# The mixer's pair loop reordered in a decoder kernel on one core

**Profile.** The page is one execution under the profiler, slowest core; times in us unless marked ns, Lnnn a source line. Parts: engine busy times, 40 slices in busy tenths (PEclk is TensorE's granted clock), DMA queues, the critical chain, the costliest instruction groups (busy, mean ns, idle before and its releaser), DMA issues. The chain is left out here.

```text
span 2806.5 us, 50979 instructions
## 1 busy us (share of the span) xinstructions
PE 2571.3 (92%) x18708; PEld 1602.8 (57%) x18708; DVE 2151.9 (77%) x3976; ACT 1811.7 (65%) x2814; POOL 1089.2 (39%) x1243
## 2 busy tenths in 40 slices
PE   7988999999999999999999999648999999999974
PEld 4555555555555555555555555337666766766742
DVE  7788777778778778778778877545888878878875
ACT  6776576576577576567567667263777767767753
POOL 1222233233233232233233234202666656656654
PEclk9999999999999999999999999769999999999997
DMA  6642332331232332142243232070000000000000
GB/s 192 180 154 85 106 117 88 105 117 68 107 117 94 106 118 95 60 151 85 73 139 102 73 124 84 31 271 16 9 28 21 17 28 20 16 28 20 16 12 15
DMA packets 86689, 230.73 MB, mean 82 GB/s; under 512 B 9120, under 2 KB 34848, under 8 KB 77344
## 3 DMA queue, kind: packets, MB, share of 16 engines
q1 hardware_dynamic: 86432, 227.37, 24.2%
HBM read 197.46 MB, written 29.88 MB: 81 GB/s over the span
## 5 line engine op out<-in xcount | busy, mean ns | idle before, releaser
L805 DVE SCALAR_TENSOR_TENSOR m_xbc<-m_raw,m_cw,m_xbc 128x512 f32<-128x512 f32 x960 | 803.0, 845 | 254.1 <-ACT m_xbc L614 235.6
L160 PE MATMUL m_pj<-m_xs,m_wp 128*128 128x512 f16 x1536 | 589.6, 384 | 3.7 <-DVE m_wp L788 2.6
L161 PE MATMUL m_pj<-m_xs,m_wp 128*128 128x512 f16 x1536 | 587.8, 383 | 0.0
L162 PE MATMUL m_pj<-m_xs,m_wp 128*128 128x512 f16 x1536 | 587.2, 382 | 0.0
L305 POOL COPY m_tails<-m_raw 128x3 f32<-128x3 f32 x320 | 108.9, 340 | 746.9 <-ACT m_xbc L614 746.8
L619 ACT ACTIVATE m_xbc<-m_xbc 128x512 f32<-128x512 f32 x320 | 201.5, 630 | 225.5 <-DVE m_xbc L805 224.8
L613 ACT ACTIVATE m_raw<-m_pj 128x512 f32<-128x512 f32 x320 | 188.7, 590 | 158.4 <-PE m_pj L162 158.3
L162 PEld LDWEIGHTS m_pj<-m_xs,m_wp 128*128 128x128 f16 x1536 | 151.5, 99 | 185.3 <-issue 7.1
L160 PEld LDWEIGHTS m_pj<-m_xs,m_wp 128*128 128x128 f16 x1536 | 154.3, 100 | 172.6 <-issue 29.5
L614 ACT ACTIVATE m_xbc<-m_pj,m_cb,m_cw 128x512 f32<-128x512 f32 x320 | 247.0, 772 | 0.0
L161 PEld LDWEIGHTS m_pj<-m_xs,m_wp 128*128 128x128 f16 x1536 | 151.5, 99 | 148.5 <-issue 5.4
(11 more groups left out here) (246 smaller groups left out, 5869.8 us busy)
## 6 DMA issues: line engine op xcount, KB each, us to landing
m_wp<-parts SPq DMA_DIRECT2D x56, 1536.0 KB, 7.3
m_cumB<-cums SPq DMA_DIRECT2D x64, 512.0 KB, 3.8
m_ecB<-ecums SPq DMA_DIRECT2D x128, 128.0 KB, 3.1
parts<-m_wp SPq DMA_DIRECT2D x8, 1536.0 KB, 6.2
m_xin<-in_x SPq DMA_DIRECT2D x8, 1024.0 KB, 10.7
m_xr<-in_x SPq DMA_DIRECT2D x8, 1024.0 KB, 7.3
x<-m_xr SPq DMA_DIRECT2D x32, 256.0 KB, 2.0
a_big<-x SPq DMA_DIRECT2D x32, 256.0 KB, 2.7
```

What stands on the lines that cost most here:

```text
L160: eng.matmul(out, ahi(k), bhi(k), start=(k == 0), stop=False)
L161: eng.matmul(out, ahi(k), blo(k), start=False, stop=False)
L162: mm = eng.matmul(out, alo(k), bhi(k), start=False, stop=(k == n - 1))
L805: dve.scalar_tensor_tensor(out=acc, in0=raw[t % 2][:, k:k + T], scalar=cw[:, ch:ch + 1, k], in1=acc, op0=ALU.mult, op1=ALU.add).then_inc(S ...
```

**Old kernel.**

- median of 3 runs: 2810.91 us (2809.17 to 2811.68)
- the profiled execution: 2808.29 us, span 2806.5 us
- TensorE / VectorE / ScalarE / GpSimd busy in the span: 92% / 77% / 65% / 39%
- mean granted TensorE clock: 0.966

**Reference program.**

```python
# mixer (x: 2 x 2048 x 512), H = 16 heads of 64, G = 128, chunks of 128 rows
zxbcdt = rmsnorm(x) @ in_proj_w.T;  z, xbc, dt_raw = split(zxbcdt)
xbc = silu(conv_b + sum(xp[:, k:k + L, :] * conv_w[:, k] for k in range(4)))   # causal convolution
xh, B, C = split(xbc);  dt = softplus(dt_raw + dt_bias);  cum = cumsum(dt * A)  # inside a chunk
scores = (C @ B.T) * exp(cum_t - cum_s) * mask * dt
Y_intra = scores @ X                               # the inner product
S = (B * exp(cum_last - cum) * dt).T @ X;  carry = exp(cum_last) * carry + S    # over the chunks
Y_inter = (C * exp(cum)) @ carry_before            # the carried product
y = rmsnorm((Y_intra + Y_inter + D * X) * silu(z)) @ out_proj_w.T
x1 = layernorm(2 * x + y)
# then, untouched by the change: cross attention with a layer norm, and a quantised FFN with a layer norm
```

**Modification.**

- ScalarE: the evacuation of the next pair's first tile stands ahead of the decay, the decay is made head by head, and the second evacuation stands between its halves (in pair 0 ahead of them).
- TensorE: the carried product stands right behind the inner one, no longer behind the fifth projection. The four output groups of the block before stand behind the fifth projection of pair 0, in one stretch, in other banks.
- The next block: the input is squared at the end of pair two instead of five, scaled in pair four, transposed and evacuated in pairs four and five (into the score banks), its low halves are made in pairs five and six, the dt product and the first three dt steps come at the end of pair six, the rest of the dt chain in pair seven, the sums behind the fifth projection of pair seven, in the score banks.
- VectorE: the second tile's convolution stands behind the first `weigh`, the third tile's wholly ahead of `inner`, the fourth's between `inner` and `carried`. The weight cuts of the first block stand elsewhere in the pair.
- The sums' transposed table is made twice, so that VectorE and ScalarE read it from two banks; the semaphores for the tables and the weights are split in two.

```diff
+def turned(blk, k):
+return sc[k % 2] if blk or k < 2 else tp[k % 2]
+made = [sc[0], sc[1], psY, sc[0]]
...
             head(n, 1)
+        select(it)
         gate_power(blk - 1)
         if more:
             tail(n, 1)
             head(n, 2)
-        select(it)
     else:
         if more:
             tail(n, 0)
             head(n, 1)
-            if j == PAIRS - 2 and blk + 1 < NBLK:
+            if j == 3 and blk + 1 < NBLK:
                 input_power(blk + 1)
             tail(n, 1)
...
     split_matmul(pe, pj[t % 2][:, :], lambda k: wp[slot][:, t, 0, k, :], lambda k: wp[slot][:, t, 1, k, :],
                  lambda k: x[:, 0, k, :], lambda k: x[:, 1, k, :], KD).then_inc(S["pj_full"], 1)
-def turn_input(blk):
+def turn_input(blk, k):
     pe.wait_ge(S["x_scaled"], blk * NC + NC)
-    after(pe, "h", blk * PAIRS * 8 - 8)
-    after(pe, "g", blk * PAIRS * 2 - 2)
-    after(pe, "b_evac", blk * PAIRS * 2 - 2)
-    for k in range(KD):
-        for c in range(NC):
-            tr = pe.transpose(turned[k][:, c * P:(c + 1) * P], xin[:, c, k * P:(k + 1) * P], ident[:, :])
...
                           lambda k: wdt[:, 0, k, :], lambda k: wdt[:, 1, k, :], KD)
     mm.then_inc(S["dt_full"], 1)
 def sums(blk):
     pe.wait_ge(S["dt_chain"], blk * CHAIN + CHAIN)
-    after(pe, "yst", blk * PAIRS * 2 - 2)
     n = H * NC
-    pe.matmul(psI[:, 0:n], tri[:, :], tabs["a"][:, :], start=True, stop=True)
-    pe.matmul(psI[:, n:2 * n], sfx[:, :], tabs["a"][:, :], start=True, stop=True)
-    pe.matmul(psI[:, 2 * n:3 * n], ones[:, :], tabs["a"][:, :], start=True, stop=True)
-    pe.matmul(psI[0:n, 256:256 + P], tabs["a"][:, :], tri[:, :], start=True, stop=True).then_inc(S["tab_full"], 1)
+    pe.matmul(sc[0][:, 0:n], tri[:, :], tabs["a"][:, :], start=True, stop=True)
+    pe.matmul(sc[0][0:n, 256:256 + P], tabs["a"][:, :], tri[:, :], start=True, stop=True).then_inc(S["tab_full"], 1)
+    pe.matmul(sc[1][:, n:2 * n], sfx[:, :], tabs["a"][:, :], start=True, stop=True)
+    pe.matmul(sc[1][:, 2 * n:3 * n], ones[:, :], tabs["a"][:, :], start=True, stop=True)
+    pe.matmul(sc[1][0:n, 256:256 + P], tabs["a"][:, :], tri[:, :], start=True, stop=True).then_inc(S["tab_full"], 1)
 def sum_squares(blk):
...
     pe.wait_ge(S["y_lo"], blk * NC + c + 1)
-    if c == 0:
-        pe.wait_ge(S["yst"], (blk + 1) * PAIRS * 2 - 1)
-        if blk == 0:
-            pe.wait_ge(S["lo_cut"], PAIRS * FILLS + 2 * KD)
-    if c == 1:
-        pe.wait_ge(S["g"], (blk + 1) * PAIRS * 2 + (2 if blk + 1 < NBLK else 0))
+    if c == 0 and blk == 0:
+        pe.wait_ge(S["lo_cut"], PAIRS * FILLS + 2 * KD)
+    if c == 2:
+        pe.wait_ge(S["yst"], (blk + 1) * PAIRS * 2 + (1 if blk + 1 < NBLK else -1))
     if c == 3:
-        pe.wait_ge(S["ln_a"], blk * NC + 2)
+        pe.wait_ge(S["ln_a"], blk * NC + 1)
     part = slice(c * P, (c + 1) * P)
     split_matmul(pe, made[c][:, :], lambda k: yhi[:, k, part], lambda k: ylo[:, k, part],
                  lambda k: wohi[:, k, :], lambda k: wolo[:, k, :], KI).then_inc(S["o_full"], 1)
 pe.wait_ge(S["const_set"], 8)
-turn_input(0)
+for k in range(KD):
+    turn_input(0, k)
 dt_product(0)
 for t in range(3):
     project(0, t)
...
     pe.wait_ge(S["silu"], it * TILES + 1)
     after(pe, "b_evac", it * 2)
-    if j == PAIRS - 1 and next_too or it == 0:
-        pe.wait_ge(S["x_lo"], (it + 1) // PAIRS * KD + KD)
+    if j == 1 and blk:
+        pe.wait_ge(S["y_scaled"], blk * NC)
     turn(0, tp[0], "xT")
     pe.wait_ge(S["silu"], it * TILES + 2)
     after(pe, "h", it * 8)
...
     pe.wait_ge(S["scaled"], it * 2 + 2)
     pe.wait_ge(S["silu"], it * TILES + 3)
     turn(2, tp[0], "b1T")
-    if j == PAIRS - 1 and next_too:
-        dt_product(blk + 1)
     if more:
         project(it + 1, 1)
     if ends:
         sum_squares(blk - 1)
     pe.wait_ge(S["silu"], it * TILES + 5)
     after(pe, "g", it * 2)
-    if ends:
-        after(pe, "ln_a", blk * NC - NC)
+    if j == 0:
+        pe.wait_ge(S["tab_read"], blk * 2 + 2)
+        pe.wait_ge(S["tab_exp"], blk * 3 + 3)
     if j == 1 and blk:
         pe.wait_ge(S["ln_a"], blk * NC)
+    if j in (5, 6) and next_too:
+        pe.wait_ge(S["x_lo"], (blk + 1) * KD + 2 * (j - 4))
+    if j == 7 and next_too:
+        pe.wait_ge(S["dt_chain"], (blk + 1) * CHAIN + 1)
     for h in range(2):
         for c in range(NC):
             mm = pe.matmul(sc[h][:, c * P:(c + 1) * P], feat(1 + h, c), feat(3 + h, c), start=True, stop=True)
...
     if more:
         project(it + 1, 2)
         project(it + 1, 3)
-    if ends:
-        output(blk - 1, 0)
-        output(blk - 1, 1)
-    if j == PAIRS - 1 and next_too:
-        sums(blk + 1)
     pe.wait_ge(S["g"], it * 2 + 2)
-    after(pe, "yst", it * 2 - 1)
-    if ends:
-        pe.wait_ge(S["ln_a"], (blk - 1) * NC + 1)
-    if j == PAIRS - 1 and next_too or it == 0:
-        pe.wait_ge(S["dt_chain"], (it + 1) // PAIRS * CHAIN + CHAIN)
+    after(pe, "yst", it * 2)
     for c in range(NC):
         for h in range(2):
             mm = pe.matmul(psY[h * HD:(h + 1) * HD, c * P:(c + 1) * P], xdt[:, c * P + h * HD:c * P + (h + 1) * HD],
                            GM[:, h, c * P:(c + 1) * P], start=True, stop=True)
     mm.then_inc(S["y_full"], 1)
-    if j == PAIRS - 2 and next_too:
-        turn_input(blk + 1)
-    if more:
-        project(it + 1, 4)
-    if ends:
-        output(blk - 1, 2)
-        output(blk - 1, 3)
     pe.wait_ge(S["h"], it * 8 + 6)
     pe.wait_ge(S["hc0"], it + 1)
-    after(pe, "yst", it * 2)
-    if j == PAIRS - 1 and next_too or it == 0:
-        pe.wait_ge(S["tab_read"], (it + 1) // PAIRS * 2 + 2)
-        pe.wait_ge(S["tab_exp"], (it + 1) // PAIRS * 3 + 3)
-    if ends:
-        pe.wait_ge(S["y_scaled"], blk * NC)
     for c in range(NC):
         for h in range(2):
             mm = pe.matmul(psI[h * HD:(h + 1) * HD, c * P:(c + 1) * P], hc[:, c, h * HD:(h + 1) * HD], feat(3 + h, c),
                            start=True, stop=True)
     mm.then_inc(S["yi_full"], 1)
+    if j in (4, 5) and next_too:
+        turn_input(blk + 1, 2 * (j - 4))
+        turn_input(blk + 1, 2 * (j - 4) + 1)
+    if j == 6 and next_too:
+        dt_product(blk + 1)
+    if more:
+        project(it + 1, 4)
+    if j == 7 and next_too:
+        sums(blk + 1)
+    if ends:
+        for c in range(NC):
+            output(blk - 1, c)
     if more:
         project(it + 1, 5)
...
-def decay(it):
+def decay(it, h):
     act.wait_ge(S["masked"], it + 1)
     act.wait_ge(S["tab_read"], it // PAIRS * 2 + 2)
-    after(act, "g", it * 2)
-    for h in range(2):
-        for c in range(NC):
-            ins = act.activation(dec[:, h, c * P:(c + 1) * P], cumB[:, h, c * P:(c + 1) * P], ACT.Exp, bias=column("ncum", it, h, c))
+    after(act, "g", it * 2 - 1 + h)
+    for c in range(NC):
+        ins = act.activation(dec[:, h, c * P:(c + 1) * P], cumB[:, h, c * P:(c + 1) * P], ACT.Exp, bias=column("ncum", it, h, c))
     ins.then_inc(S["exp"], 1)
...
-    act.wait_ge(S["tab_full"], blk + 1)
-    after(act, "cum_out", blk * 32)
+    act.wait_ge(S["tab_full"], blk * 2 + 2)
+    after(act, "ecum_out", blk * 16)
     after(act, "w_set", blk)
-    act.activation(ecumT[:, :], psI[0:H * NC, 256:256 + P], ACT.Exp).then_inc(S["tab_exp"], 1)
     for n, dst in enumerate((tabs["ws"][:, :], both["dl"][:, blk % 2, :])):
-        act.activation(dst, psI[:, (n + 1) * H * NC:(n + 2) * H * NC], ACT.Exp).then_inc(S["tab_exp"], 1)
+        act.activation(dst, sc[1][:, (n + 1) * H * NC:(n + 2) * H * NC], ACT.Exp).then_inc(S["tab_exp"], 1)
+    act.activation(ecumT[:, :], sc[1][0:H * NC, 256:256 + P], ACT.Exp).then_inc(S["tab_exp"], 1)
 input_squares(0)
...
     turned_back(it, 0)
     if ends:
         square(it - 1)
-    elif j < PAIRS - 1:
-        decay(it)
-    if more:
-        evac(n, 0)
-    turned_back(it, 1)
-    if more:
-        evac(n, 1)
-    if ends:
-        decay(it)
-    elif j == PAIRS - 1:
-        decay(it)
-        if next_too:
-            exp_u(blk + 1)
-    if more:
-        silu(n, 0)
     if cut:
         cut_high(cut, 0)
         cut_high(cut, 1)
+    if more:
+        evac(n, 0)
+    turned_back(it, 1)
+    if j == PAIRS - 1 and next_too:
+        exp_u(blk + 1)
+    if ends:
+        if more:
+            evac(n, 1)
+        decay(it, 0)
+    else:
+        decay(it, 0)
+        if more:
+            evac(n, 1)
+    decay(it, 1)
+    if more:
+        silu(n, 0)
     if ends:
         y_high(blk - 1, 0)
     elif it:
         square(it - 1)
+    if cut:
+        cut_high(cut, 2)
     if more:
         evac(n, 2)
+        silu(n, 1)
+    if cut:
+        cut_high(cut, 3)
+        cut_high(cut, 4)
+    if more:
+        evac(n, 3)
     if ends:
         y_high(blk - 1, 1)
     if more:
-        silu(n, 1)
-    if cut:
-        cut_high(cut, 2)
-        cut_high(cut, 3)
-    if more:
-        evac(n, 3)
         silu(n, 2)
     if cut:
-        cut_high(cut, 4)
         cut_high(cut, 5)
     elif it < PAIRS:
         for k in range(KD):
```

(178 more changed lines are left out.)

24 lines of the change are left out of this document (7 added, 17 removed).

**Forecast.** TensorE was taken as the bound, with idle time to win at the block ends. 37 (three waits) + 5 (output groups) - 7 (new waits) + 5 (first block) = 40 us less, so 2770 us, range 2748 to 2798.

**Outcome.** Change in run time: -2.8%.

The changed kernel takes 2731.95 us (median of 4 runs, 2730.89 to 2733.71) against 2810.27 us: a ratio of 0.9718, 95% interval 0.9706 to 0.9731, so 78 us less.

The account below looks back on a forecast made before the run.

Parts of the forecast that it names:

- The direction and the bound: Whole kernel: TensorE bounds where the change acts, only its idle time can be won; faster by over 0.2%: 0.85.
- three waits of 5.3 us together: Block ends: TensorE's waits for the last dt step, sums' reading and scaled x all go, 37 us over seven.
- a fourth: Output groups at block ends: their wait for the low halves of y goes, 5 us over the seven.
- this term: Seven block ends: 37 us from three waits, plus 5 us from the output groups, less 7 us for new waits.
- The new waits of 1 us a block end: Block ends: four output groups in one stretch bring new waits, 1 us each, 7 us given back.
- The four waits that were counted: Block ends: last dt step, sums' reading, scaled x (5.3 us each block end together); low halves of y (5 us in all).
- the earlier dt chain and the later sums: Block ends: dt product one pair earlier and sums behind the fifth projection, with earlier transposes, remove three waits, 37 us.
- That an ordinary pair had nothing to win: Between block ends: whole 10 us slices show no TensorE idle, so the forecast counted no gain there.
- That the first block would gain 5 us: First block: TensorE waits 17.0 us for xw, of which 5 us were counted as won.
- VectorE's weight cuts only change places there: First block: moving VectorE's weight cuts was taken as only a reordering, beside a 5 us gain.
- The other side: All 64 pairs: moved carried product and second evacuation cost 1 us each, giving 2835 us; chance of slower 0.10.

**Why the prediction was too small.**

**The direction and the bound were right.** TensorE bounds the mixer, and the change could only win its idle time. The kernel went from 2810.27 to 2731.95 us, 78 us less, where 40 us less (2770 us, at best 2748) had been predicted. Behind the first block no idle is left in the rows: busy 250.00 of 250 us in the stretch from 860 us, where it was 241.12.

**The main cause is the seven block ends, worth about 69 of the 78 us.** The prediction put them at 35 us net: three waits of 5.3 us together (for the end of the dt chain, for the sums' bank to be read, for the scaled x), 5 us in all for a fourth, less 7 us for new ones. The four intervals of a block end took 126.0 us in one block before and 115.9 us after, 0.9 us of which only moved: 9.1 us, and 9 to 11 us in the others. With the two edits inside the pairs made alone in the kernel before, the block ends kept their length and the kernel took 2797.86 us, 12 us less than before; with these two edits undone in the changed kernel it took 2750.73 us, still 61 us below the 2811.58 us of the kernel before in that round.

**The step that failed is the size of this term: 5.0 us net a block end, where 9.1 us were won.** In the fourth block, from start to start:

- The new waits of 1 us a block end did not come. The four output groups in one stretch take 20.7 us, 96 products at 0.216 us, with no gap. This is 1.0 us.
- Three waits were left out of the sum: for the weighed scores in pair six (0.75 us), for the low halves of the next input in pair seven (0.46 us) and for the transposed-back B (0.58 us). This is 1.8 us.
- The four waits that were counted, 6.0 us a block end by their rows, were 2.70, 2.10, 1.37 and 0.86 us, 7.0 us, since the rows understate each gap, as a matmul's end is modelled: 2.53 us in the row was 2.68 us between starts, 1.94 was 2.09. This is 1.0 us.
- A rest of 0.3 us lies in the products themselves.

Seven times 9.1 us is 64 us. The other 5 to 6 us are the first block's end, which won 11 us, and three block ends before in which the granted clock fell to 0.50 behind a wait (the rows show 0.50 in four places between 355 and 1610 us); after, it stayed at 1.00 in that stretch. The prediction had no term for the clock.

**Which part of the change did it at the sums.** The prediction named the earlier dt chain and the later sums together. With the sums alone put back ahead of the inner product, the kernel took 2742.93 us, 11 us more than 2731.95, and TensorE waited 1.5 us at each block end again for the last step of the chain. So the earlier start was not enough; the later place, behind inner product, carried product and a projection, was needed too. It is worth 11 of the 69 us; the other moves together brought the rest.

**That an ordinary pair had nothing to win was wrong.** The prediction read slices with 10.00 of 10 us busy as full. A pair took 23.1 us and takes 22.4 us. Some two thirds of the difference, 0.45 us, is a wait for the transposed-back B, which ScalarE made behind 3.7 us of table load and decay: the state products started 2.12 us after the scores instead of 1.78 and then took 0.1 us longer, and the row showed 0.17 us of idle. With the evacuation and this B put ahead of the decay in the kernel before, it took 2801.25 us, 10 us less. The carried product's place saves 0.26 us a pair in the products, but alone it left the time at 2813.64 us, ratio 1.0004 (0.9995 to 1.0014), since TensorE just waited longer for B (10.8 us instead of 5.2). With both edits in the kernel before, a wait for the scaled x took most of it, and a pair took 22.6 us; it reached 22.4 us only in the changed kernel. In the changed kernel the pair order is worth 19 us, in the kernel before 12 us: other waits took the rest there. The Trainium skill (Perfetto Trace Analysis, Identifying the Most-Contended Engine) warns of this reading: TensorE's matmul occupancy is no good measure of how near it is to its limit, and it names the weight loads' busy share, next to the rate of floating-point work, instead. The traces agree in direction: in the stretch from 860 us matmul busy rose by 4%, from 241.12 to 250.00 us, weight loads' busy by 7%, from 142.06 to 151.59 us, and a block got 5.5% shorter, from 218.3 to 206.4 us.

**That the first block would gain 5 us was wrong.** Its first five intervals went from 133.9 to 145.6 us. "VectorE's weight cuts only change places there" was the step that failed: on VectorE the third tile's cut now stood ahead of the weighing and waited for ScalarE's half of it, 28.3 us in five pairs, and TensorE waited 16.3 us for the weighed scores. With this one cut moved behind the weighings, the kernel took 2712.5 us, some 19 us less than the changed one, and the five intervals took 126.9 us, 7 us less than before. Some 10 of the 19 us are TensorE's waits; up to 9 us, an estimate, are the granted clock, which rose from 0.92 to 0.98 in this stretch (before: 0.95). The cut's place cost a fifth of what the rest of the change won.

**The other side did not come true.** The strongest case against the change was a new wait of 1 us in each of the 64 pairs. The carried product right behind the inner one never waited for the carry's steps in the stretch from 355 to 1610 us.

**What stays open.** The waits for the scaled x, for the sums' bank, for the weighed scores and for the low halves were not put back one by one in the changed kernel; that they are gone is read from its trace. Why the clock fell behind some waits and not behind the same waits in other blocks is not known, and neither is how much the first block's clock cost by itself.

**What to carry to other kernels.**

Where a pipelined engine is the bound, measure its loop from start to start and compare that with the sum of its products' spacings; here the wait rows came out below the idle time that they stand for, and the longest few below that. A wait that goes is not yet won, though: where an engine's products or a wait got shorter in the kernel before, other waits grew (for the weighed scores from 3.6 to 7.6 us, for B from 5.2 to 10.8). Put work whose input comes from a long chain behind products that are ready anyway, in banks that nobody needs soon, instead of only starting the chain earlier. And after moving an instruction on an in-order engine, look at what now stands behind its wait: one cut in the wrong place cost 19 us.

**What the runs showed of the hardware.**

- A change between products with 64-column weights (inner and carried, shown as 128*64) and products with 128-column weights has a price even without a wait. In the kernel before,

```profile
858.87 1.09 PE L560 MATMUL m_psY<-m_GM,m_xdt 128*64 128x128 f32 x16
859.90 0.39 PE L160 MATMUL m_pj<-m_xs,m_wp 128*128 128x512 f16 x1
...
862.59 1.09 PE L581 MATMUL m_psI<-m_xbc,m_hc 128*64 128x128 f32 x16
863.62 0.39 PE L160 MATMUL m_pj<-m_xs,m_wp 128*128 128x512 f16 x1
...
866.22 1.04 PE L502 MATMUL m_tp<-m_ident,m_xbc 128*128 128x128 f32 x8
```

  a projection ahead of the carried product takes 2.69 us from start to start and one ahead of a transpose 2.60 us; the inner product takes 1.03 us there, ahead of a projection, and 0.92 us in the changed kernel, ahead of the carried product. It is not the type: transposes are fp32 like the inner product, and the change from projection to transpose costs nothing. Inner product, projection, carried product, projection take 1.03 + 2.69 + 1.03 + 2.60 = 7.35 us, in the order inner, carried, two projections 0.92 + 0.98 + 5.19 = 7.09 us.
- The granted clock fell to its lower level for a few us behind waits of TensorE of 1.2 to 2.5 us, in four places of the kernel before between 355 and 1610 us, and products of 512 columns then started 0.43 us apart instead of 0.216.
- ScalarE's switch to the decay's table took 1.28 us as a row, and the decay began 1.31 us after the end of the instruction ahead of the load (1456.04 to 1457.35 us); so next to nothing came on top of the load.
